# Old-weight scaling at the end of a step, 512-token routing pipelines, expert weights broadcast from DRAM, and the attention mask by selection

**Profile.** One profiled execution on the slowest core, in us unless ns is written; L12 is line 12 of the kernel. 1 busy time (PEld: TensorE's weight loads), 2 busy tenths in 40 slices (PEclk: granted clock), 3 DMA queues, 4 the chain that ended last, 5 costly groups with the idle time before them and its releaser, 6 DMA issues. The chain is left out here.

```text
span 1697.3 us, 24366 instructions
## 1 busy us (share of the span) xinstructions
PE 1317.6 (78%) x7220; PEld 735.2 (43%) x7220; DVE 956.8 (56%) x2776; ACT 705.8 (42%) x1651; POOL 235.9 (14%) x198
## 2 busy tenths in 40 slices
PE   3762999999989999975569956578777765399997
PEld 1320233333333333334436645556566544256655
DVE  5433677677767777713434449666666533454553
ACT  1331366666656666650142215545544431321221
POOL 3331000000000000003220016411111173200000
PEclk9775599999989999995579978799999885599999
DMA  3115411221111221001000000000000000000000
GB/s 97 56 56 95 132 30 29 50 37 30 30 30 30 48 39 29 2 7 44 1 1 1 0 0 0 1 1 1 1 1 1 1 0 0 1 7 7 12 12 12
DMA packets 40446, 39.56 MB, mean 23 GB/s; under 512 B 8685, under 2 KB 37678, under 8 KB 39182
## 3 DMA queue, kind: packets, MB, share of 16 engines
q1 hardware_dynamic: 40334, 38.20, 10.3%
HBM read 29.46 MB, written 8.39 MB: 22 GB/s over the span
## 5 line engine op out<-in xcount | busy, mean ns | idle before, releaser
L486 DVE CUSTOM_DVE_ANT_0 attn_junk<-attn_ring,w_causal 128x896 bf16<-128x896 f32 (+7 forms) x512 | 374.8, 757 | 148.3 <-PE attn_ring L559 89.1
L469 ACT ACTIVATE attn_probs<-attn_score_ps 128x512 f32<-128x512 f32 (+3 forms) x768 | 345.5, 491 | 253.9 <-PE attn_score_ps L627 177.5
L559 PE MATMUL attn_ring<-attn_k_stack,attn_q_stack 72*128 72x512 bf16 (+3 forms) x768 | 221.1, 348 | 61.1 <-DMA attn_q_stack<-qk_parts 29.0
L623 PE MATMUL attn_score_ps<-attn_q_stack,attn_k_stack 74*128 74x512 bf16 (+3 forms) x768 | 230.7, 337 | 5.5 <-issue 3.8
L602 PE MATMUL attn_out_ps<-attn_probs,attn_V_slot 128*32 128x512 f32 (+3 forms) x1536 | 170.5, 517 | 7.1 <-ACT attn_probs L469 4.7
L1055 ACT ACTIVATE ffn_gated<-ffn_gate_ps 128x512 f32<-128x512 f32 x112 | 66.9, 597 | 236.0 <-PE ffn_gate_ps L1030 236.0
L559 PEld LDWEIGHTS attn_ring<-attn_k_stack,attn_q_stack 72*128 72x128 bf16 x768 | 61.6, 99 | 219.7 <-DVE attn_maxima L486 138.2
L1083 DVE TENSOR_TENSOR ffn_product<-ffn_up_ps,ffn_gated 128x512 f32<-128x512 f32 x96 | 66.3, 690 | 145.1 <-PE ffn_up_ps L1033 145.1
L1030 PE MATMUL ffn_gate_ps<-xT,w_ffn_gate 128*128 (+1 forms) x224 | 117.2, 604 | 12.1 <-PEq L80 12.1
L1033 PE MATMUL ffn_up_ps<-xT,w_ffn_up 128*128 (+1 forms) x224 | 116.1, 600 | 0.0
L623 PEld LDWEIGHTS attn_score_ps<-attn_q_stack,attn_k_stack 74*128 74x128 bf16 x768 | 74.7, 99 | 86.2 <-ACT attn_probs L469 40.6
(11 more groups left out here) (280 smaller groups left out, 1959.0 us busy)
## 6 DMA issues: line engine op xcount, KB each, us to landing
attn_k_stack<-qk_parts SPq DMA_DIRECT2D x48, 192.0 KB
qk_parts<-in_qk_parts_sb SPq DMA_DIRECT2D x16, 384.0 KB, 2.9
attn_q_stack<-qk_parts SPq DMA_DIRECT2D x64, 64.0 KB
attn_q_stack<-qk_parts SPq DMA_DIRECT2D x32, 96.0 KB
x<-in_x SPq DMA_DIRECT2D x8, 256.0 KB, 4.9
attn_q_stack<-qk_parts SPq DMA_DIRECT2D x64, 32.0 KB
out_x_in<-in_x SPq DMA_DIRECT2D x64, 32.0 KB, 2.0
out<-ffn_result SPq DMA_DIRECT2D x64, 32.0 KB, 1.8
```

The source lines that it names most:

```text
L469: nc.scalar.activation(probs[:, r % 2, g, lo:], score_ps[n % 3][:, lo:], ACT.Exp, scale=HEAD_DIM ** -0.5).then_inc(exp_done, 1)
L486: nc.vector.tensor_tensor_reduce(out=junk[:, G0(G) % 2, 0:width], in0=ring[G0(G) % 2][:, 0:width], in1=w["causal"][:, SEQ - width:SEQ], sc ...
L559: mm = nc.tensor.matmul(ring[p][:, c:c + width], q_stack[0:72, slot, i // TILES, g, i % TILES * P:(i % TILES + 1) * P], k_stack[0:72, slot ...
L623: mm = nc.tensor.matmul(score_ps[n % 3][:, lo:], k_stack[0:STACK, h, g, j * P:(j + 1) * P], q_stack[0:STACK, h, half, g, lo:], start=True, ...
```

**Old kernel.**

| what | value |
|---|---|
| median of 3 runs | 1693.97 us (1693.43 to 1706.19) |
| profiled execution: its time, its span | 1699.27 us, 1697.3 us |
| busy: TensorE, VectorE, ScalarE, GpSimd | 1317.6, 956.8, 705.8, 235.9 us |
| mean granted TensorE clock | 0.866 |

**Reference program.**

```python
# layer 0, attention: 16 heads of 8, causal
scores = einsum('bhqd,bhkd->bhqk', q, k) * scale
attn = softmax(where(causal, -inf, scores))          # future keys masked
x = x + (einsum('bhqk,bhkd->bhqd', attn, v) @ wo + bo)
# layer 0, experts: 16 routed (top 2) and 2 shared, all computed densely
h = silu(xn @ wg) * (xn @ wu) * comb[:, expert]      # xn = layernorm(x)
x = x + h @ wd + shared
# layer 1, memory: 16 steps of 64 tokens (x 4 sequences), each with a gradient step
g = grad(loss)(mem);  clip = min(1 / (norm(g) + 1e-6), 1)
surp = eta * surp - g * clip;  mem = beta * mem + surp
x = x + q + rmsnorm(silu(q @ w0.T) @ w1.T)           # read with the final memory
# layer 1, experts: 16 routed (top 4, sigmoid gates, a bias) and a shared one
```

**Patch.** Five things are changed. (1) In the recurrence the scaling of the old weights for the next step stands at the end of ScalarE's step, and there is one filler product less. (2) Attention: the mask on the diagonal is no product into the scores before the exponential any more; GpSimd sets the masked probabilities to zero after it, with a third buffer of probabilities, and the value products stand two score products later. (3) For the first 512 queries the row maxima are taken by plain reductions over two or four heads at once, from scores to which a mask product was added; 16 tasks of a unit become 6. (4) Output projection or memory read, norm and routing become one pipeline per 512 tokens; the routing weights are stored to DRAM in float32. (5) The expert layers load each chunk's weights from there, broadcast over partitions, in four slots, instead of the spread product.

```diff
 # recurrence, ScalarE
             for c in range(STEPS):
-                if c:
-                    act.wait_ge(S["w1_new"], c)
-                    act.wait_ge(S["base_ready"], c)
-                    nc.scalar.activation(older[:], mems[(c + 1) % 2][:], ACT.Copy, scale=fades[:, 1, c:c + 1]).then_inc(S["older_ready"], 1)
                 for i in range(2):
                     act.wait_ge(S["aT_done"], 2 * c + i + 1)
...
+                if c + 1 < STEPS:
+                    act.wait_ge(S["base_ready"], c + 1)
+                    nc.scalar.activation(older[:], mems[c % 2][:], ACT.Copy, scale=fades[:, 1, c + 1:c + 2]).then_inc(S["older_ready"], 1)
-FILL = 5
+FILL = 4
 # attention
+EARLY_GROUPS = [(i, tuple(range(g, g + n))) for i, n in ((0, 4), (1, 4), (2, 2), (3, 2)) for g in range(0, HEAD_GROUP, n)]
-        probs = m.sb("probs", [P, 2, HEAD_GROUP, GROUP])
+        probs = m.sb("probs", [P, 3, HEAD_GROUP, GROUP])
...
+                    for r, (half, j) in enumerate(ROUND_LIST):
+                        if j < half * TILES:
+                            continue
+                        lo = j * P - half * GROUP
+                        pool.wait_ge(exp_done, CHUNKS * u + HEAD_GROUP * (r + 1))
+                        settle(pool, settled)
+                        block_ = probs[:, r % 3, :, lo:lo + P]
+                        nc.gpsimd.affine_select(out=block_, in_=block_, pattern=[[0, HEAD_GROUP], [1, P]], compare_op=ALU.is_ge,
+                                                fill=0.0, base=0, channel_multiplier=-1).then_inc(masked, 1)
...
+            def reduced(G, p, heads, i):
...
+                nc.vector.reduce_max(maxima[:, p, 0, heads[0]:heads[-1] + 1, i], src, mybir.AxisListType.X).then_inc(ring_read, 1)
...
+            def scores_for(G, p, slot, heads, i):
...
+                for n, g in enumerate(heads):
+                    at = n * stride
+                    nc.tensor.matmul(ring[p][:, at:at + width], q_stack[0:72, slot, 0, g, i * P:(i + 1) * P],
+                                     k_stack[0:72, slot, g, 0:width], start=True, stop=False)
+                    mm = nc.tensor.matmul(ring[p][:, at + i * P:at + width], w["future_bf"][:], w["ident_bf"][:],
+                                          start=False, stop=True)
...
-                        if diagonal:
-                            mm = nc.tensor.matmul(score_ps[n % 3][:, lo:lo + P], w["ident_bf"][:], w["future_bf"][:],
-                                                  start=False, stop=True)
                         mm.then_inc(scored, 1)
-                        if g == 1 and r:
+                        if g == 3 and r:
                             values(r - 1)
 # VectorE's loop of the output projection, now with norm and routing
+            for g in range(GROUPS + 2):
+                if g >= 2:
+                    route.take_logits(dve, g - 2)
+                if g < GROUPS:
...
+                    route.statistics(dve, g)
+                if g >= 2:
+                    route.choose(dve, g - 2)
+                if g < GROUPS:
+                    route.scale(dve, g)
 # experts
-                            nc.tensor.matmul(comb_ps[:], spread[:, c], comb3_v[:, g], start=True,
-                                             stop=True).then_inc(comb_shown, 1)
...
+                    for c in range(routed):
+                        slot = c % COMB_SLOTS
...
+                        for e in range(per):
+                            src = comb_v[g, per * c + e:per * c + e + 1]
+                            sp.dma_start(comb_rows[each * e:each * e + each, slot], src.to_broadcast([each, GROUP])).then_inc(comb_loaded[slot], 16)
```

More of the change, by code:

```diff
@@ L287, in _, with cost @@
             batches(pe, body)
+DIAGONAL = 2 * TILES
+EARLY_GROUPS = [(i, tuple(range(g, g + n))) for i, n in ((0, 4), (1, 4), (2, 2), (3, 2)) for g in range(0, HEAD_GROUP, n)]
 def attention_schedule():
[L292 to L296, removed]
+    early = [("reduce", heads, i) for i, heads in EARLY_GROUPS]
+    late = [("max", g, i) for i in range(KEY_TILES // 2, KEY_TILES) for g in range(HEAD_GROUP)]
+    tasks = early[:3] + [("out", 1)] + early[3:] + late[:2] + [("rows", 0)] + late[2:8] + [("out", 0)] + late[8:] + [("rows", 1)]
+    def cost(t):
+        if t[0] == "out":
+            return 900
+        if t[0] == "rows":
+            return 600
+        if t[0] == "reduce":
+            return 110 + len(t[1]) * (t[2] + 1) * P
+        return 230 + (t[2] + 1) * P
     width = lambda half, j: GROUP - max(0, j * P - half * GROUP)
@@ L663 @@
 COMB_ROWS = 96
+COMB_SLOTS = 4
 def pairs(engine, body):
@@ L761, in _ @@
         def _(sp):
[L762 to L771, removed]
+            for g in range(GROUPS):
+                for t in range(TILES):
+                    for half in range(2):
+                        sp.dma_start(route.x_v[64 * half:64 * half + 64, g, t],
+                                     x_v[2 * g + t // 2, 2 * (t % 2) + half]).then_inc(x_loaded[g], 16)
@@ L773, in _ @@
+            for g in range(GROUPS):
+                route.store_comb(sp, g)
+            route.all_stored(sp)
         @block.gpsimd
         def _(pool):
[L775 to L782, removed]
@@ L784, in _, with bias @@
-            pairs(pool, body)
-            norm.root(pool)
+            def bias(g):
+                pool.wait_ge(x_loaded[g], 128)
+                nc.gpsimd.tensor_tensor(route.x_v[:, g], route.x_v[:, g], w["bo"][:].unsqueeze(1).to_broadcast([P, TILES, P]),
+                                        ALU.add).then_inc(biased, 1)
+            bias(0)
+            for g in range(GROUPS):
+                if g + 1 < GROUPS:
+                    bias(g + 1)
+                route.root(pool, g)
         @block.tensor
@@ L788, in _ @@
         def _(pe):
[L789 to L810, removed]
+            def turn_attention(g):
+                wait(pe, aT_ready, g - 1)
+                for b in range(BATCH):
+                    mm = nc.tensor.transpose(a_ps[g % 2][:, b * P:(b + 1) * P], keep.attn[:, b, g], w["ident"][:])
+                mm.then_inc(a_turned, 1)
+            def project(g):
+                pe.wait_ge(aT_ready, g + 1)
+                wait(pe, x_ready, g - 1)
+                for t in range(TILES):
+                    mm = nc.tensor.matmul(y_ps[g % 2][:, t * P:(t + 1) * P], aT[:, g % 2, t * P:(t + 1) * P], w["wo"][:],
+                                          start=True, stop=True)
+                mm.then_inc(y_done, 1)
@@ L812, in _ @@
         @block.scalar
         def _(act):
[L814 to L827, removed]
@@ L829, in _, with keep_aT @@
-            pairs(act, copies)
+            def keep_aT(g):
+                act.wait_ge(a_turned, g + 1)
+                wait(act, y_done, g - 1)
+                nc.scalar.copy(aT[:, g % 2].rearrange("p (c b s) -> p c b s", c=2, b=BATCH),
+                               a_ps[g % 2][:].rearrange("p (b c s) -> p c b s", b=BATCH, c=2)).then_inc(aT_ready, 1)
+            keep_aT(0)
+            for g in range(GROUPS + 2):
+                if g + 1 < GROUPS:
+                    keep_aT(g + 1)
+                if 1 <= g <= GROUPS:
+                    route.keep_xT(act, g - 1)
+                if g >= 2:
+                    route.gate(act, g - 2)
+                if g >= 3:
+                    route.keep_comb(act, g - 3)
@@ L984, in expert_stage @@
-def expert_stage(nc, keep, w, name, routed, shared_rows, store=None):
+                    route.statistics(dve, g)
+                if g >= 2:
+                    route.choose(dve, g - 2)
+                if g < GROUPS:
+                    route.scale(dve, g)
+def expert_stage(nc, keep, w, name, routed, shared_rows, comb, store=None):
     chunks = routed + 1
     rows = lambda c: shared_rows if c == routed else P
-    gate_w, up_w, down_w, spread = w[name + "_gate"], w[name + "_up"], w[name + "_down"], w[name + "_spread"]
+    gate_w, up_w, down_w = w[name + "_gate"], w[name + "_up"], w[name + "_down"]
+    per = EXPERTS // routed
+    each = P // per
@@ L1591, in memory_read_stage, with _, open_up, read_out @@
         block = stack.enter_context(nc.Block())
+        @block.sync
+        def _(sp):
+            for g in range(GROUPS):
+                route.store_comb(sp, g)
+            route.all_stored(sp)
         @block.tensor
         def _(pe):
-            def read_out(g, q):
-                pe.wait_ge(h_ready, g + 1)
-                wait(pe, yr_ready, g - 1)
+            def open_up(g):
+                for i in range(HALVES_IN):
+                    wait(pe, h_ready, HALVES_IN * (g - 1) + i + 1)
+                    nc.tensor.matmul(a_ps[i][:], mem[:, W0 + i * P:W0 + (i + 1) * P], qT_v[:, g], start=True,
+                                     stop=True).then_inc(a_done, 1)
+            def read_out(g):
+                pe.wait_ge(h_ready, HALVES_IN * (g + 1))
+                wait(pe, yg_ready, g - 1)
@@ L1602, in read_out @@
                 mm.then_inc(y_done, 1)
```

(116 more changed lines are left out.)

468 lines of the change are left out of this document (245 added, 223 removed).

**Effect.** New time over old: 0.8936, so faster.

The changed kernel takes 1519.29 us (median; 1518.04 to 1520.26); the kernel before, timed beside it, 1700.08 us. The ratio is 0.8936, 95% interval 0.8896 to 0.8976: 10.6% faster.

The account below looks back on a forecast made before the run. No engine was taken as full over the whole span; each stage is set by its own chain. Gains of 29 (recurrence), 21 (experts), 40 (attention) and 18 us (routing) sum to 108 us, giving 1586 us, range 1530 to 1645.

Parts of the forecast that it names:

- Routing, forecast 18 us: Two stretches of projection or memory read plus routing, run as pipelines over eight groups of 512 tokens: about 18 us less together.
- about 104 and 95 us: Forecast lengths, before the change, of the two stretches of projection or memory read plus routing, TensorE often at half clock.
- 9 to 10 us of VectorE: Routing pipelines: estimated VectorE time per 512 tokens, with eight such groups plus a tail.
- Attention, forecast 40 us: Attention: fewer mask products (about 25 us of TensorE) and fewer VectorE maxima, against GpSimd's selection; 40 us less net, least certain.
- the selection on GpSimd at 1.26 us: Attention: cost set against the gain, eight selections per unit of 512 elements, each priced like GpSimd's 512-element addition.
- The strongest way to a slower kernel: Attention: selection's 1.26 us waited for in full in 128 diagonal rounds, no gain in attention or routing; 161 us more, 1805 us.
- Recurrence, forecast 29 us: Recurrence: scaling old weights in the step's idle end starts the activation some 1.95 us earlier in 15 steps, about 29 us.
- a filler product less costs nothing: Recurrence: dropping one filler product was said to cost nothing if the clock stays up.
- Expert layers, forecast 21 us: Expert layers, set by TensorE: 96 spread products of 0.22 us leave its chain, 21 us; replacing loads run four chunks ahead.

**Why the forecast had the right sign and too small a gain.**

**The main cause of the gain.** The largest part of the 180 us between the two profiled spans is the routing: the two stretches between attention or recurrence and the expert layers took 255.1 us and now take 177.9, 77 us less. With the phases put back, and the routing weights still passing through DRAM unsplit, the kernel took 1575.18 us for 1519.29, and the two stretches 237.2 us. So 59 us come from running projection or memory read, norm and routing as a pipeline over groups of 512 tokens, and 18 us from the dropped split in three bfloat16 parts and its handoffs. In the 59 us are three smaller edits that came with the pipelines (no ring of two buffers for x, no copies on GpSimd, one product of the memory read moved from GpSimd to VectorE, at most some 12 us by estimate); what they are worth alone was not run. The rest is 51 us in attention, 31 us in the recurrence and 20 us in the expert layers.

**Routing, forecast 18 us: the term that was wrong.** The step that failed is the length of the two stretches before the change. The forecast set them at "about 104 and 95 us", 199 together, and by its gain of 18 us the two pipelines at 181 (9 to 10 us of VectorE for each of eight groups, plus a tail). The stretches had taken 120.2 and 134.9 us, 255.1 together: attention ended at 756.6 us and the first expert product came at 876.8; the recurrence ended at 1347.8 and the next first expert product came at 1482.7. The forecast's rows show no cut at these instructions, only round stretches of the trace, and 56 us of the time that the change acts on were missing. All but 3 us of the term's error is this. The pipelines took 80.0 and 97.9 us, 177.9 together, close to the forecast, but that is partly luck: a group of 512 tokens followed the one before after 7.2 and 8.5 us, less than the 9 to 10 forecast (VectorE was busy 6.8 and 8.2 us per group, 54.38 and 65.39 us over eight), and the start and the end took more, 22 and 30 us.

**Attention, forecast 40 us, measured 50.7: near in sum, wrong in parts.** The forecast took its gain from half of TensorE's mask products, at 100 ns each, and from VectorE's six reductions in place of 16 masked maxima, for which it said that TensorE's weight loads had waited 138 us; against it stood the selection on GpSimd at 1.26 us. The 138 us were those of all 32 maxima of a unit; in the changed kernel 63.0 us remain for the 16 that stay and 10.8 for the reductions. With the products put back and the selection taken out the kernel took 1535.78 us, 16.5 us more, or 32 ns a product. A selection took 0.634 us, and value products and their weight loads waited for it 1.7 us in all. Edit by edit, reductions alone took attention from 572.9 to 558.3 us, a third buffer of probabilities with the value products two scores later to 539.6, and the selection to 522.2. The parts do not add up in any order: with the new order and the selection but the old 16 masked maxima, the kernel took 1591.78 us, and attention 593.4, longer than in the kernel before. A fall of the granted clock (0.90 for 0.98) explains little of it: with 256 mask products kept beside the masked maxima (1589.91 us, attention 589.9) an estimated 55 to 59 of the 68 us above the changed kernel's 522.2 stand at full clock. So the later value products and the selection paid only together with the reductions. Why masked maxima do so badly beside them, in TensorE's one queue, stays open: the later place and the selection were not run apart with masked maxima.

The Trainium skill, "VectorE: DVE Perf Modes", Rules for kernel authors, calls `tensor_reduce` the slowest VectorE operation and advises to consider restructuring. Here the trace disagrees: a reduction over 1024 columns took 1222 ns, as did a masked maximum over 1024, which needs 83 ns more to read its result; and the kernel with reductions is the faster one.

**The strongest way to a slower kernel** was a selection waited for in full in 128 rounds, 161 us. It did not come: the selections are 81.2 us of work in all, and TensorE waited for them 1.7 us. Later exponentials run beside them: a selection starts at 253.60 us, for instance, and three exponentials from 253.78 to 255.08.

**Recurrence, forecast 29 us, measured 30.6: right, with an error hidden in it.** The activation starts 0.73 us after its products in place of 2.94. With the scaling put back at the start of the step and all else as changed, the recurrence took 259.3 us for 223.9, 35 us more. That is 4.8 us above the 254.5 of the kernel before, which had the same placement but five filler products, and in which GpSimd waited for an earlier weight update than now (an edit that the list of changes does not name). So the move gave 35 us, and by one trace each the two edits beside it cost some 5 in that placement. That a filler product less costs nothing, as the forecast had it, was not shown, and which of the two edits costs was not run. The mean granted clock was 0.93 with the scaling at the start of the step, before the change and put back, and 0.95 in the changed kernel; what part of the 35 us is the clock's was not isolated.

**Expert layers, forecast 21 us, measured 20.0: right.** 96 spread products of 0.22 us on TensorE's chain are gone. TensorE is busy nearly throughout these stages (113.74 of 115.3 us and 205.12 of 214.6 before), and its busy time falls by 6.5 and 13.7 us where the stages fall by 6.5 and 13.5. No run put the products back alone. The loads landed in 2.0 to 3.2 us in the median, with the DMA engines moving 94 GB/s in layer 1's experts, the stores of the result included. VectorE waited 9.4 us for them in all; in layer 1 these waits are not on the chain that ended last.

**What to carry to other kernels.**

Before a stage is priced, cut it at its first and last instructions; the gain of overlapping phases is the whole stretch less the pipeline's length, so an error in the stretch goes in full into the forecast. Where no engine fills a stretch (TensorE, the busiest, had 60.21 us of 120.2 here), look for waits in one piece, of one engine for a whole phase of another, and pipeline across groups, even if that makes more small instructions. In a queue that serves two loops in a fixed order, single edits are not to be priced one by one: the reductions were worth 15 us of attention alone and 71 us with the third buffer, the later value products and the selection in place.

**What the hardware showed.**

- GpSimd took 0.634 us for a selection of 128x512 float32 elements in place, and 1.262 us for an addition of two operands over as many elements. The Trainium skill, "GPSIMD Engine Reference", Instruction dispatch, says that the two operands of an instruction take turns at one read port; the factor of two between the two rows agrees with that.
- The mean granted clock in attention was lower the longer TensorE's weight loads waited for VectorE's maxima: 0.98 in the changed kernel (63.0 and 10.8 us for the two kinds of maxima), 0.96 before (138.2 us) and 0.90 with masked maxima and the selection (162.8 us). With 256 mask products added to the last it was 0.92, and attention took 589.9 us for 593.4. That the waits lowered the clock was not shown.
